# Nine small bias copies issued from the GpSimd queue in place of the SyncE queue

### Which function is being tuned?

```python
nodes = node_features @ Wn.T + bn
edge_proj = edge_features @ We.T + be
for l in range(3):
    msgs = nodes[src] + nodes[dst] + edge_proj
    agg = segment_sum(msgs, dst, num_segments=n)
    h = concatenate([nodes, agg], axis=-1) @ W1[l].T + b1[l]
    h = relu(layernorm(h, ln_g[l], ln_b[l]))
    nodes = h @ W2[l].T + b2[l] + nodes
qkv = nodes @ Wqkv.T + bqkv
attended = attention(qkv, heads=8) @ Wo.T + bo
# ... then a layer norm and a graph attention layer with 12 heads
```

### Which lines change?

The nine copies `bias_p` to `brow` and the two waits ahead of them move from the SP program to the GpSimd program, behind the constants and ahead of its wait for the last weight job. The SP queue goes from weight group 1 straight to the edge weights and group 2. Sizes, semaphores and all else stay as they were.

```diff
@@ @block.sync
             for g in range(1, G_N):
                 load(g)
-            sp.wait_ge(bias_split, 1)
-            sp.wait_ge(brow_zero, 1)
-            r = 0
-            for i, rows in enumerate(((L + 1) * C, (L + 1) * C, L * C)):
-
-                for p in range(3):
-                    sp.dma_start(brow[32 * i + p:32 * i + p + 1, 0:rows * 128].rearrange("o (r n) -> o r n", n=128),
-                                 bias_p[r:r + rows, p, :]).then_inc(in_brow[i], 16)
-                r += rows
             sp.dma_start(we_sb[:], we).then_inc(in_we, 16)
             for g in range(G_N, GROUPS):
                 load(g)
@@ @block.gpsimd
                 nc.gpsimd.affine_select(out=sel[:], in_=sel[:], compare_op=ALU.not_equal, fill=1.0, base=-32 * part,
                                         pattern=[[-1, 2 * NH1]], channel_multiplier=1).then_inc(sel_ready, 1)
+
+            pool.wait_ge(bias_split, 1)
+            pool.wait_ge(brow_zero, 1)
+            r = 0
+            for i, rows in enumerate(((L + 1) * C, (L + 1) * C, L * C)):
+
+                for p in range(3):
+                    pool.dma_start(brow[32 * i + p:32 * i + p + 1, 0:rows * 128].rearrange("o (r n) -> o r n", n=128),
+                                 bias_p[r:r + rows, p, :]).then_inc(in_brow[i], 16)
+                r += rows
 
             pool.wait_ge(lo_ready, JOBS)
             nc.gpsimd.memset(ft[:, :, DH1:DH1 + 1], 1.0).then_inc(ft_ones, 1)
```

### What did one profiled run look like?

One profiled execution on the slowest core, in us unless ns is written; L12 is line 12 of the kernel. 1 busy time (PEld: TensorE's weight loads), 2 busy tenths in 40 slices (PEclk: granted clock), 3 DMA queues, 4 the chain that ended last, 5 costly groups with the idle time before them and its releaser, 6 DMA issues.

```text
span 158.1 us, 2709 instructions
## 1 busy us (share of the span) xinstructions
PE 147.0 (93%) x1017; PEld 136.8 (87%) x1017; DVE 136.2 (86%) x230; ACT 109.0 (69%) x183; POOL 5.1 (3%) x22
## 2 busy tenths in 40 slices
PE   6989999999989999979999979999999989979990
PEld 6988999999779999959999959999999979956780
DVE  6987897999889999879999978997959989844974
ACT  3069624987594998587697769498596898057860
POOL 6000000000000000000000000000000000000023
PEclk9999999999999999999999999999999999999996
DMA  4998899999999999968878970049900000000002
GB/s 139 402 419 333 301 431 417 440 410 427 427 417 422 422 420 408 382 270 292 282 245 308 343 321 5 2 106 261 222 12 0 2 4 0 0 0 4 0 0 100
DMA packets 5826, 37.13 MB, mean 235 GB/s; under 512 B 1044, under 2 KB 1622, under 8 KB 2390
## 3 DMA queue, kind: packets, MB, share of 16 engines
q1 hardware_dynamic: 5593, 36.77, 62.0%
q10 hardware_dynamic: 221, 0.20, 0.4%
HBM read 36.52 MB, written 0.39 MB: 234 GB/s over the span
## 4 chain that ended last, share of the span: by engine, by line
PE 69%; DVE 22%; ACT 5%; issue 2%; DVEq 0%; ACTq 0%
PE bank L368 16%; PE bank L365 15%; PE bank L374 15%; DVE xhat L946 4%; PE bank L490 3%; DVE w_lo L991 2%; DVE stats L936 2%; DVE shared L924 2%; PE bank L395 2%; PE bank L595 2%; PE bank L591 2%; PE bank L599 2%; PE bank L401 2%; DVE shared L955 2%; ACT w_hi L762 1%
## 5 line engine op out<-in xcount | busy, mean ns | idle before, releaser
L991 DVE TENSOR_TENSOR w_lo<-ring,w_hi 128x1152 fp32r<-128x1152 f32 x52 | 68.8, 1351 | 2.2 <-ACT w_hi L762 2.1
L762 ACT CAST w_hi<-ring 128x1152 fp32r<-128x1152 f32 x52 | 58.7, 1158 | 8.5 <-PE bank L374 4.4
L365 PE MATMUL bank<-w_hi,aggT_hi 128*128 128x384 f32 x84 | 19.9, 344 | 0.0
L368 PE MATMUL bank<-w_lo,aggT_hi 128*128 128x384 f32 x84 | 19.4, 338 | 0.0
L374 PE MATMUL bank<-w_hi,aggT_lo 128*128 128x384 f32 x84 | 19.0, 341 | 0.0
L365 PE MATMUL bank<-w_hi,nodesT_hi 128*128 128x384 f32 x72 | 18.0, 358 | 0.0
L368 PE MATMUL bank<-w_lo,nodesT_hi 128*128 128x384 f32 x72 | 16.6, 337 | 0.0
L374 PE MATMUL bank<-w_hi,nodesT_lo 128*128 128x384 f32 x72 | 16.4, 335 | 0.0
L368 PEld LDWEIGHTS bank<-w_lo,aggT_hi 128*128 128x128 f32 x84 | 14.9, 188 | 0.4 <-DVE w_lo L991 0.4
L365 PEld LDWEIGHTS bank<-w_hi,aggT_hi 128*128 128x128 f32 x84 | 14.7, 188 | 0.5 <-ACT aggT_hi L728 0.5
L374 PEld LDWEIGHTS bank<-w_hi,aggT_lo 128*128 128x128 f32 x84 | 14.7, 188 | 0.1
(11 more groups left out here) (153 smaller groups left out, 221.7 us busy)
## 6 DMA issues: line engine op xcount, KB each, us to landing
ring<-wstream SPq DMA_DIRECT2D x26, 1152.0 KB, 10.1
ring<-wo SPq DMA_DIRECT2D x1, 2304.0 KB, 13.3
shared<-ef SPq DMA_DIRECT2D x4, 512.0 KB, 5.9
we_sb<-we SPq DMA_DIRECT2D x1, 768.0 KB, 5.1
x_sb<-x SPq DMA_DIRECT2D x1, 384.0 KB, 4.4
out<-ring SPq DMA_DIRECT2D x3, 128.0 KB, 1.7
small<-small_in ACTq DMA_DIRECT2D x1, 161.0 KB, 3.8
brow<-bias_p SPq DMA_DIRECT2D x6, 6.0 KB
```

The costliest lines, as they stand in the source:

```text
L365: pe.matmul(bank[:, 0:HF], his[i], w_hi[:, js, i, :], start=start and i == 0, stop=False)
L368: pe.matmul(bank[:, 0:HF], his[i], w_lo[:, js, i, :], start=False, stop=False)
L762: nc.scalar.copy(w_hi[:, j % JSLOTS, :, :], ring[:, g % SLOTS, part * JU:(part + 1) * JU, :]).then_inc(hi_ready, 1)
L991: V.tensor_tensor(w_lo[:, j % JSLOTS, :, :], ring[:, g % SLOTS, part * JU:(part + 1) * JU, :], w_hi[:, j % JSLOTS, :, :].bitcast(F32), ALU ...
```

### What were the times without the change?

| | before |
|---|---|
| time, median of 3 | 159.86 us (159.8 to 159.91) |
| profiled execution | 159.87 us |
| its span, first to last instruction | 158.1 us |
| mean granted TensorE clock | 0.991 |
| TensorE matmul busy | 147.0 us (93%) |
| VectorE busy | 136.2 us (86%) |
| ScalarE busy | 109.0 us (69%) |
| GpSimd busy | 5.1 us (3%) |
| DMA moved | 37.13 MB, 235 GB/s over the span |

### Faster or slower?

The kernel needs nearly the same time, 0.32% more.

The changed kernel took 160.35 us (median of 6 runs, 160.25 to 160.56) against 159.84 us for the kernel before (159.69 to 159.91): ratio 1.0032, 95% interval 1.0021 to 1.0043. It is slower by 0.5 us. The span of the profiled execution is 158.6 us, against 158.1 us.

The account below looks back on a forecast made before the run. The prediction took TensorE as the bound in the first 41 us. From 159.86 us, plus a 1.5 us stall, minus 0.4 us given back, it forecast 161.0 us, range 159.6 to 163.0, slower at 0.65.

Parts of the forecast that it names:

- No gain from the early stream: Edge weights and group 2 leave about 10 us sooner, but TensorE does not wait for them: no gain counted.
- The bias product as the place of the loss: TensorE needs all nine copies at its first bias product, at 19.05 us; late copies would stall it there.
- the stall of 1.5 us: TensorE's wait at its first bias product, because the last copy was put at 20.6 us instead of by 19.05 us.
- 1.18 us per issue on GpSimd: Assumed time GpSimd takes to issue each of nine copies, half as much again as SP's 0.79 us.
- what could make it worse: Small packets queue beside full streams while VectorE works nearly throughout; a further 0.25 us per copy is 2.2 us more.
- The 2.1 us: Landing time of a small load, added after the nine issues to place the last copy at 20.6 us.
- The break-even: Copies on GpSimd reach the 19.05 us bias product in time if each takes at most 1.01 us.
- The give-back of 0.4 us: VectorE and ScalarE get ahead behind the stall and give back up to 0.6 us of TensorE's waits; 0.4 us counted.
- The range: Forecast time of the whole changed kernel: 159.6 to 163.0 us around 161.0 us.

### Why the prediction named twice the loss, and what set the time

**The cause.** The kernel is slower by 0.5 us (160.35 against 159.84 us) because TensorE waits for the last of the nine bias copies at its first bias product, and the last copy lands later than before. Before, it landed at 18.91 us by the trace's completion events, and the product started at 19.05 us. With the change it landed at 19.30 us in one profile and 19.84 us in another, and the product started at 19.44 and 19.98 us, each time 0.14 us behind it. With that product alone moved six products later the kernel took 159.80 us, the same as before (159.81 us), though the last copy still landed at 19.5 us. With the changed kernel run again the loss was there again: 160.40 against 159.77 us.

**Why the copies land late.** They are issued sooner and faster than before: nine in 4.78 us from 8.14 us on, against 7.09 us on SyncE. But each takes 5.3 to 7.4 us from issue to landing, beside DMA engines that are full throughout: first with the early loads, and from 15 us on with the edge weights and the next weight groups, which now follow at once. With these held back until 14.7 us and the copies left on GpSimd, the last copy landed at 18.0 us and the kernel took 159.78 us, no loss. With three more copies ahead of the nine each delayed the last by 0.76 us, and the kernel took 164.56 us. So the loss needs the copies beside the early stream; either without the other costs nothing. Whether copies on another queue than GpSimd's would land as late beside that stream was not run. The Trainium skill, page "DMA: Bandwidth & Descriptors", section "Queues, rings and completion order", says that each DMA engine takes turns between its queues, a packet at a time; the 0.76 us per small copy beside a full stream agree with it, but no run here looked at single engines.

**No gain from the early stream: right.** The prediction held that edge weights and weight group 2 loaded early help nothing, because nothing on TensorE's path waits for them. With the copies left out altogether and the stream early, the kernel took 159.75 against 159.81 us, ratio 0.9991 (0.9981 to 1.0000). The DMA was full until 15 us already; what the early issue filled was the hole of 15 to 18 us (busy share 0.65 to 1.04), and group 2 was in at 22.0 us instead of 22.8 in that run, with VectorE not there for it before 24.3.

**The bias product as the place of the loss: right. What makes it wait, and how long: wrong.** The step that failed is the stall of 1.5 us. The prediction took 1.18 us per issue on GpSimd and 2.1 us for the landing, and so the last copy at 20.6 us. Measured were 0.53 us per issue (4.78/9) and a landing of 6.9 to 7.4 us: 19.3 to 19.8 us, which moves the product by 0.39 to 0.93 us. The stall was priced as a slow issue, and the issue is fast: with its true price the prediction's own sum gives 8.14 + 4.78 + 2.1 = 15.0 us, four microseconds before the product, and no loss. It said itself that GpSimd is in time up to 1.01 us per issue. So that the forecast was slower, and by no more than about twice too much, is luck: two errors of 4 to 6 us each, the issues too slow and the landing too short, nearly cancel. The true reason, small transfers beside full streams, stood in the prediction only as what could make it worse. The 2.1 us were read from the load of the indices, issued at 0.73 us, before the DMA engines filled (busy share 0.15 from 1 to 2 us). Better rows were at hand: the node features, issued at 1.64 us, took 4.4 us, with the edge features in flight beside them, and the last copy of the kernel before, issued at 14.2 us, took 4.7 us by its completion events. The 2.1 us also count from the start of the issue, so that the sum holds the last issue twice; without that it gives 19.4 us, closer to the measured landing, again by the same two errors.

**The break-even rested on slack that was not there.** That TensorE went on to its first bias product without a pause was taken for slack: by the prediction's own terms the copies had landed at 14.95 + 2.1 = 17.05 us, two microseconds ahead of the product. Measured was 18.91 us, and the product followed as fast as it follows a landing that it waits for (0.14 us). With that known, any delay of the last landing is a loss one for one: 0.39 and 0.93 us of landing are 0.39 and 0.93 us of product.

**The give-back of 0.4 us: wrong.** The prediction expected VectorE and ScalarE to use the stall to get ahead and remove TensorE's 0.6 us of waits for the low parts of the weights. In both profiles of the changed kernel these three waits are there again, 0.6 us in all. In the second of them VectorE did not get ahead: it was 0.7 us late itself, with weight group 1 (17.75 us instead of 17.02), and then waited 0.34 us for products of TensorE that the stall had delayed. What the stall cost stayed lost to the end of the stage: the first bias product is 0.93 us late, and the one at 41.58 us comes 0.92 us late, at 42.50.

**The range** held the time, and the direction came out as forecast, for the reason given above; the sum was 161.0 us where 160.35 was measured.

**The strongest rival in the trace** was weight group 1, which landed at 18.5 us in the first profile of the changed kernel. It held up `vlr`, a small VectorE result that the edge product needs, and that product came 0.49 us late, 0.10 us more than the bias product. In the second profile group 1 was in at 17.75 us and `vlr` was ready 1.3 us ahead of the edge product; that execution took 160.71 us, 0.94 us above the kernel before, and its bias product was 0.93 us late. So group 1 can add on some executions; it is not what makes the loss. Why it was later in that one profile stays open.

### What carries over to other kernels?

A small copy that a busy engine needs soon is priced by its landing beside what else is in flight (here 5 to 7 us for 4.5 or 6 KB), not by its issue or by the landing of a lone transfer. Before work is put in flight earlier, ask which waiting engine needs it. Here none did, so it could only delay the small transfers that have a reader, and to hold it back to 14.7 us cost nothing (159.78 us). "No pause" in a trace is not slack: compare the last completion of the transfer with the start of its reader, and that distance with the one where the reader is known to wait.

### What did the runs show that was not expected?

- GpSimd issues these copies in 0.51 us each (median), SyncE took 0.73 us; with what lies between two issues, 0.53 and 0.79 us. The Trainium skill, page "SBUF — State Buffer", section "SBUF: two separate sides", says that VectorE in some modes locks GpSimd out of writing descriptors. The issues show nothing of it: all nine took 0.505 to 0.74 us, also those beside VectorE's one-hot matrices from 10.55 us on. But an issue that has ended is not a packet that moves: in all five runs with the copies on GpSimd the first packet of its queue started at 12.0 to 12.2 us, 3.9 to 4.0 us after the first issue. The DMA engines were full in that time and VectorE was busy; no run tells whether either is the reason.
- The last completions of a transfer lag behind the others. Of the 16 completions of weight group 1 without any copies, the median came at 15.4 us, the fourteenth at 15.8 and the last at 17.3 us; of the last 16 of the bias copies in the changed kernel's second profile, at 18.2, 19.0 and 19.8 us. A reader waits for the last one. Which engines lag the trace does not say.
- After 3.1 us without products TensorE's granted clock fell to 0.50 and was back at 1.00 by 28 us, which cost about 1.6 us (4.8 us of loss against 3.2 us of delay); the waits of 0.26 and 0.83 us did not change the mean clock (0.991 and 0.998, against 0.991 before).
- Of 29 runs of the kernel before, 8 took more than 159.95 us, up to 160.65; of the 12 without copies, all lay between 159.71 and 159.80. That fits a product which hangs on the last completion of the copies, but no profile of such a long run was taken.
